# Turned items for blocks 8 to 15 of a factorization tower, with the rows of blocks 1, 4, 5 and 6

## The edit

32 turned items, not 16: blocks 8 to 15 are contracted, and the product takes the gathered rows of blocks 1, 4, 5 and 6. Groups fall from 112 to 96, items stay 128, and the tiles of weights stay 128. The turned items begin at group 33, one for two groups, from group 64 on six for ten; ScalarE sums those before group 64, and from there GpSimd takes every second one. VectorE copies blocks 9 to 15 to `feat`. `z_turned` has a buffer of its own, set to zero by GpSimd at the start. Its transposition into a PSUM slot and the addition by VectorE give way to matmuls that add it into `z_ps`. Loads of the dense inputs and of the first layer's weights come three chunks later, each with a wait.

```diff
-S0 = 10
-NJ = 4
-TURNED = [(j, t) for j in range(NJ) for t in range(BT)]
-GROUPS = [(k, j) for k in range(NK) for j in range(k + k % 2) if k not in range(S0, S0 + 4) or j >= NJ]
+QUAD = [1, 4, 5, 6]
+TURNS = range(8, NK)
+TURNED = [(n, t) for n in range(len(TURNS)) for t in range(BT)]
+GROUPS = [(k, j) for k in range(NK) for j in range(k + k % 2) if k not in TURNS or j not in QUAD]
...
-for g, (k, j) in enumerate(GROUPS):
+ITEMS, ON_POOL = [], []
+POOL_FROM = 64
+due, n = 0, 0
+for g in range(NG):
     ITEMS += [("group", g)]
-    n = (g - FIRST_GROUP[S0 + 3]) // 2
-    if g % 2 == 1 and 0 <= n < len(TURNED):
+    due += 0.6 if g >= POOL_FROM else 0.5
+    ready = n < len(TURNED) and g >= FIRST_GROUP[TURNS[TURNED[n][0]]] + 1
+    if not ready:
+        due = min(due, 1)
+    elif due >= 1 and g < NG - 4:
         ITEMS += [("turned", TURNED[n])]
+        if g >= POOL_FROM and n % 2 == 1:
+            ON_POOL += [TURNED[n]]
+        due, n = due - 1, n + 1
...
-ON_POOL = [TURNED[n] for n in (4, 6, 8, 10, 11, 13, 15)]
...
-W_FROM = 5
+W_FROM = 8
+
+DVE_COPIES = 9
...
+        z_turned = sb("z_turned", [P, BT, 2, P])
...
             def load_z(n):
+                sp.wait_ge(t_made, CHUNK * (W_FROM + n - 1))
                 sp.dma_start(z_sb[:, n, :], dense_z[:, n, :]).then_inc(dense_loaded, 16)
...
         def _(pool):
+            nc.gpsimd.memset(z_turned[:], 0.0).then_inc(z_turned_zeroed, 1)
...
-                if k == S0:
-                    pool.wait_ge(f_transposed, LOOKED_UP[-1] + 1)
-                    nc.gpsimd.memset(z_turned, 0.0).then_inc(z_turned_zeroed, 1)
...
-                for k in range(4, NK):
+                for k in range(4, DVE_COPIES):
                     if i == FIRST_ITEM[k]:
                         copy_fields(k)
...
-            def add_turned_z():
-                dve.wait_ge(z_transposed, 1)
-                nc.vector.tensor_tensor(z_sb[:, 2:4, :], t_ps[:, FILL["turned z", 0] % T_SLOTS, :, :], z_sb[:, 2:4, :],
-                                        ALU.add).then_inc(z_turned_added, 1)
...
                 if g == FIRST_GROUP[k]:
+                    if k >= DVE_COPIES:
+                        dve.wait_ge(f_transposed, k + 1)
+                        dve.wait_ge(f_copied, k)
+                        nc.vector.tensor_copy(feat[:, k, :], fields_at(k)).then_inc(f_copied, 1)
                     dve.wait_ge(f_copied, k + 1)
...
-            def transpose_turned_z():
+            def add_turned_z():
                 pe.wait_ge(turned_on_pool, len(ON_POOL))
                 pe.wait_ge(turned_on_act, len(ON_ACT))
-                slot_free(pe, FILL["turned z", 0])
                 for s in range(2):
                     for t in range(BT):
-                        last = nc.tensor.transpose(t_ps[:, FILL["turned z", 0] % T_SLOTS, s, P * t:P * (t + 1)],
-                                                   z_turned[:, t, s, :], ident[:])
-                last.then_inc(z_transposed, 1)
+                        nc.tensor.matmul(z_ps[:, s, P * t:P * (t + 1)], z_turned[:, t, s, :], ident[:],
+                                         start=False, stop=False)
...
             def contract_turned(x):
-                j, t = x
+                turn, t = x
+                k = TURNS[turn]
                 i = ITEM["turned", x]
+                pe.wait_ge(f_copied, k + 1)
...
-            pe.wait_ge(p_made, NI - 1)
+            pe.wait_ge(p_made, NI - 2)
             for n in (0, 1):
                 sum_h1((0, 1), n)
+            add_turned_z()
             for m in range(m, NG // BATCH_G):
                 sum_batch(m)
-            pe.wait_ge(z_turned_added, 1)
```

More of the change, by code:

```diff
@@ L44 @@
 NT = 2 * NG
-ITEMS = []
-for g, (k, j) in enumerate(GROUPS):
+ITEMS, ON_POOL = [], []
+POOL_FROM = 64
+due, n = 0, 0
+for g in range(NG):
     ITEMS += [("group", g)]
-    n = (g - FIRST_GROUP[S0 + 3]) // 2
-    if g % 2 == 1 and 0 <= n < len(TURNED):
+    due += 0.6 if g >= POOL_FROM else 0.5
[3 more added lines that the diff above has]
+    elif due >= 1 and g < NG - 4:
         ITEMS += [("turned", TURNED[n])]
+        if g >= POOL_FROM and n % 2 == 1:
+            ON_POOL += [TURNED[n]]
+        due, n = due - 1, n + 1
+assert n == len(TURNED), n
 NI = len(ITEMS)
@@ L66 @@
         K_AT[what, at] = sum(4 if w == "turned" else 1 for w, _ in K_AT)
-NP = NG + 4 * NJ
+NP = NG + 4 * len(TURNS)
 CHUNK = 8
@@ L100 @@
     FILLS += [("block", k) for k in range(4, NK) if i == FIRST_ITEM[k]]
-    FILLS += [("turned z", 0)] if i == NI - 1 else []
     FILLS += [("item", i)]
@@ L108, in z_row, with turned_z_row @@
     return 2 * (t // ROUND) + i, 32 * (t % BATCH_T) + t % ROUND // BATCH_T
-def turned_z_row(j, side, f):
-    return 2 + side, 32 * (f // 2) + 32 - 2 * NJ + 2 * j + f % 2
+def turned_z_row(n, side, f):
+    return 2 + side, 32 * (f // 2) + 32 - 2 * len(TURNS) + 2 * n + f % 2
 def tile_pairs(t):
@@ L165, in dlrm_tower @@
         table = [w1_sb[:, 0:2, :], z_sb[:, 0:2, :], z_sb[:, 2:4, :]]
-        z_turned = rest2[:].rearrange("p i w -> p (i w)").rearrange("p (t s m) -> p t s m", t=BT, s=2)
         rest = [w1_sb[:, 2:4, :], w2_sb[:].rearrange("p (i a) n -> p i (a n)", i=2), rest2]
@@ L207, in dlrm_tower @@
         turned_on_act = sem("turned_on_act")
-        z_transposed = sem("z_transposed")
-        z_turned_added = sem("z_turned_added")
         dense_loaded = sem("dense_loaded")
@@ L231, in h1_at @@
         def h1_at(m):
-            return t_ps[:, FILL[("item", NI - 2) if m < 2 else ("turned z", 0)] % T_SLOTS, m % 2, :]
+            return t_ps[:, FILL["item", NI - 3 + m // 2] % T_SLOTS, m % 2, :]
         def h2_at(m):
@@ L241, in slot_free @@
                 what, n = FILLS[fill - T_SLOTS]
-                if what == "turned z":
-                    eng.wait_ge(z_turned_added, 1)
-                elif what == "item":
+                if what == "item":
                     eng.wait_ge(p_made, n + 1)
@@ L314, in _ @@
                 pool.wait_ge(folded, 5 * (n + 1))
-                pairs = tile.rearrange("p (s a b) e -> p s a b e", s=2, a=4)
-                at = 32 - 2 * NJ + 2 * j
-                nc.gpsimd.tensor_tensor(z_turned[:, t, :, :].rearrange("p s (a m) -> p s a m", a=4)[:, :, :, at:at + 2],
+                _, row = turned_z_row(turn, 0, 0)
+                pairs = tile.rearrange("p (s a i) e -> p s a i e", s=2, a=4)
+                nc.gpsimd.tensor_tensor(z_turned[:, t, :, :].rearrange("p s (a m) -> p s a m", a=4)[:, :, :, row:row + 2],
                                         pairs[:, :, :, :, 0], pairs[:, :, :, :, 1], ALU.add).then_inc(turned_on_pool, 1)
@@ L332, in sum_turned @@
                     for f in range(8):
-                        _, row = turned_z_row(j, s, f)
-                        last = nc.scalar.activation(tile[:, 8 * s + f, :], tile[:, 8 * s + f, :], ACT.Copy,
-                                                    accum_out=z_turned[:, t, s, row:row + 1])
+                        _, row = turned_z_row(turn, s, f)
+                        of = tile[:, 8 * s + f, :]
+                        last = nc.scalar.activation(of, of, ACT.Copy, accum_out=z_turned[:, t, s, row:row + 1])
                 last.then_inc(turned_on_act, 1)
@@ L388, in make_z @@
                     dve.wait_ge(dense_loaded, 16 * NZ)
-                else:
-                    dve.wait_ge(z_turned_added, 1)
                 nc.vector.tensor_tensor(z_sb[:, 2 * n:2 * n + 2, :], z_ps[:], z_sb[:, 2 * n:2 * n + 2, :],
                                         ALU.add).then_inc(z_made, 1)
-            def add_turned_z():
-                dve.wait_ge(z_transposed, 1)
-                nc.vector.tensor_tensor(z_sb[:, 2:4, :], t_ps[:, FILL["turned z", 0] % T_SLOTS, :, :], z_sb[:, 2:4, :],
-                                        ALU.add).then_inc(z_turned_added, 1)
             def slot_to_multiply(i):
@@ L411, in multiply_turned @@
             def multiply_turned(x):
-                j, t = x
+                turn, t = x
                 i = ITEM["turned", x]
                 slot_to_multiply(i)
[L415 to L418, removed]
+                n = GATHERED.index(QUAD[0])
+                for k in QUAD:
+                    dve.wait_ge(gathered[GATHERED.index(k)], 128)
                 fields = emb[:, n:n + 4, t:t + 1, :].rearrange("p c o w -> p o c w").broadcast_to([P, 2, 4, 2 * EMBED])
@@ L436, in _ @@
             for i, (what, n) in enumerate(ITEMS):
-                if i == ROUND // 2 + SUM_LAG:
+                if i == ITEM["group", ROUND // 2 - 1] + SUM_LAG + 1:
                     make_z(0)
-                if i == NI - 1:
-                    add_turned_z()
                 if what == "group":
@@ L521, in contract_turned @@
             def contract_turned(x):
-                j, t = x
+                turn, t = x
+                k = TURNS[turn]
                 i = ITEM["turned", x]
+                pe.wait_ge(f_copied, k + 1)
                 slot_free(pe, FILL["item", i])
-                at = K_AT["turned", j]
```

(20 more changed lines are left out.)

## What the kernel has to compute

```python
e = jnp.stack([tbl_f[ids[:, f]] for f in range(32)], axis=1)   # 512 x 32 x 64
p, q = e[:, ROW_IDX], e[:, COL_IDX]                            # 512 x 496 x 64
z = jnp.einsum('bne,hne,bnh->bn', p, kernel, q)                # 512 x 496
h = jnp.concatenate([z, dense_ctx], axis=1)                    # 512 x 512
h = jnp.maximum(h @ W_top1 + b_top1, 0.0)                      # 512 x 512
h = jnp.maximum(h @ W_top2 + b_top2, 0.0)                      # 512 x 256
y = h @ W_top3                                                 # 512 x 1
```

## The kernel as it stood

| | |
|---|---|
| median of three runs | 223.61 us (223.5 to 223.69) |
| profiled execution, its time / its span | 223.85 us / 222.0 us |
| busy: PE, VectorE, ScalarE, GpSimd | 214.0, 172.1, 51.1, 126.2 us |
| contractions of groups, L549 | x1792, 110.6 us busy |
| sums of batches, L569 | x896, 59.5 us busy |
| contractions of turned items, L531 | x256, 17.1 us busy |
| products of groups, L431 / of turned items, L420 | x112, 132.2 us / x16, 19.5 us |
| sums of turned items on ScalarE, L334 | x144, 241 ns, and a read of the accumulator after each |
| gathers, L299 | x104, 101.9 us, mean 980 ns, 31.2 us of issue between them |
| shares of the chain that ended last | PE 58%, POOL 22%, ACT 7%, issue 7%, DMA 3% |

### Its profile

One profiled execution on the slowest core, in us unless ns is written; L12 is line 12 of the kernel. 1 busy time (PEld: TensorE's weight loads), 2 busy tenths in 40 slices (PEclk: granted clock), 3 DMA queues, 4 the chain that ended last, 5 costly groups with the idle time before them and its releaser, 6 DMA issues.

```text
span 222.0 us, 7326 instructions
## 1 busy us (share of the span) xinstructions
PE 214.0 (96%) x3225; PEld 80.0 (36%) x3225; DVE 172.1 (78%) x170; ACT 51.1 (23%) x312; POOL 126.2 (57%) x152
## 2 busy tenths in 40 slices
PE   7899999999897999999999999999999999999994
PEld 3344433333332333333333333323333333433441
DVE  3998477898686888888889989969999999942111
ACT  3312011110101010011010129967545346000101
POOL 4887777777777877777777775051455554100000
PEclk9699999999999999999999999999999999999999
DMA  5603231514134262626262324303021100000000
GB/s 199 227 18 63 85 119 33 122 34 118 32 96 149 33 209 33 212 33 213 34 209 38 115 28 128 94 3 99 3 94 38 62 3 3 0 3 0 0 0 0
DMA packets 7988, 16.56 MB, mean 75 GB/s; under 512 B 2571, under 2 KB 2703, under 8 KB 7958
## 3 DMA queue, kind: packets, MB, share of 16 engines
q1 hardware_dynamic: 4630, 12.69, 17.4%
q0 software_dynamic: 3328, 3.41, 7.9%
HBM read 16.10 MB, written 0.00 MB: 73 GB/s over the span
## 4 chain that ended last, share of the span: by engine, by line
PE 58%; POOL 22%; ACT 7%; issue 7%; DMA 3%; DVE 1%; DVEq 0%; ACTq 0%
PE t_ps L549 28%; POOL emb L299 22%; PE z_ps L569 14%; ACT prod L334 7%; PE t_ps L603 6%; PE t_ps L531 4%; PE t_ps L623 3%; DMA emb<-tbl,ids_sb 2%; PE t_ps L501 2%; DMA ids_sb<-ids 1%; DVE prod L431 1%; DVE prod L420 1%; PE t_ps L511 0%; DVE prod L452 0%; ACT feat L325 0%
## 5 line engine op out<-in xcount | busy, mean ns | idle before, releaser
L431 DVE TENSOR_TENSOR prod<-t_ps,feat 128x1024 f32<-128x1024 f32 x112 | 132.2, 1218 | 23.6 <-PE t_ps L549 21.6
L299 POOL DMA_INDIRECT emb<-tbl,ids_sb x104 | 101.9, 980 | 32.4 <-issue 31.2
L549 PE MATMUL t_ps<-feat,k_sb 64*32 64x512 f32 x1792 | 110.6, 591 | 0.3 <-DVE prod L431 0.3
L569 PE MATMUL z_ps<-prod,ones_at 64*32 64x512 f32 x896 | 59.5, 589 | 0.0
L549 PEld LDWEIGHTS t_ps<-feat,k_sb 64*32 64x32 f32 x1792 | 32.1, 106 | 57.8 <-issue 45.2
L334 ACT ACTIVATE prod<-prod 128x64 f32<-128x64 f32 x144 | 34.5, 241 | 21.4 <-DVE prod L420 21.4
L312 POOL TENSOR_TENSOR prod<-prod 128x512 f32<-128x512 f32 (+4 forms) x35 | 21.4, 611 | 29.4 <-DVE prod L420 27.3
L325 ACT ACTIVATE feat<-t_ps 128x512 f32<-128x512 f32 x13 | 7.8, 596 | 97.2 <-PE t_ps L501 86.8
L569 PEld LDWEIGHTS z_ps<-prod,ones_at 64*32 64x32 f32 x896 | 17.2, 107 | 30.9 <-issue 26.8
L334 ACT ACTIVATION_READ_ACCUMULATOR prod<-prod 128x1 f32 x144 | 26.9, 187 | 0.0
L420 DVE TENSOR_TENSOR prod<-t_ps,emb 128x1024 f32<-128x1024 f32 x16 | 19.5, 1218 | 0.6 <-PE t_ps L531 0.6
(11 more groups left out here) (46 smaller groups left out, 62.2 us busy)
## 6 DMA issues: line engine op xcount, KB each, us to landing
k_sb<-k_tiles SPq DMA_DIRECT2D x16, 512.0 KB, 4.1
emb<-tbl,ids_sb POOLq DMA_INDIRECT x104, 2.9
z_sb<-short_tables SPq DMA_DIRECT2D x2, 512.0 KB, 4.8
z_sb<-dense_z SPq DMA_DIRECT2D x4, 256.0 KB
w_sb<-w SPq DMA_DIRECT2D x4, 256.0 KB
w_sb<-short_tables SPq DMA_DIRECT2D x1, 512.0 KB, 3.5
w_sb<-w SPq DMA_DIRECT2D x1, 512.0 KB
ids_sb<-ids SPq DMA_DIRECT2D x1, 64.0 KB, 1.9
```

The lines of the kernel that those rows point to most:

```text
L299: pool.indirect_dma_start(emb[:, n, t, EMBED * i:EMBED * (i + 1)], None, tables[f], bass.IndirectOffsetOnAxis(ap=ids_sb[:, t, f:f + 1], ax ...
L431: nc.vector.tensor_tensor(prod[:, i % P_SLOTS, :, :], t_ps[:, FILL["item", i] % T_SLOTS, :, :], row_fields, ALU.mult).then_inc(p_made, 1)
L549: last = nc.tensor.matmul(t_ps[a:a + 32, FILL["item", i] % T_SLOTS, side, :], k_sb[at, K_AT["group", g], a:a + 32], feat[at, x, :], start= ...
L569: last = nc.tensor.matmul(z_ps[a:a + 32, i, :], ones_at[half, 31 - at:63 - at], prod[half, ITEM["group", g] % P_SLOTS, side, :], start=(at ...
```

## On the chip

New time over old: 0.9887, so faster.

The changed kernel takes 220.76 us (median, 220.73 to 220.91) against 223.65 us: 2.9 us less. The ratio on record is 0.9887 with a 95% interval of 0.9863 to 0.991, that is 2.0 to 3.1 us less; the ratio of the two medians, 0.9871, lies within. Its profiled execution took 220.76 us, its span is 219.0 us (222.0 us before). The forecast was 217.9 us, so 5.7 us less, range 215.8 to 220.8 us: the time lies just inside the slow end of the range, and half of the forecast gain came. A difference under 2% counts as "same", an outcome to which the forecast gave 3 in 100.

The account below looks back on a forecast made before the run. TensorE and VectorE were taken to share the limit from about 71 us on. Terms: -6.9 (batches) + 0.7 (turned z) - 1.0 (gathers, net) + 1.5 (stalls) = -5.7 us, giving 217.9 us, 8 in 10 between 215.8 and 220.8 us.

Parts of the forecast that it names:

- Eight batches fewer, 6.9 us: Behind block 8: 16 further groups become turned items, so eight batches of sums at 0.86 us leave TensorE, 6.9 us less.
- Turned z, 0.7 us lost: Transposes of turned z (1.02 us) and a VectorE addition give way to eight f32 matmuls put at 1.7 us: 0.7 us lost.
- The gathers, 1.0 us gained net: At blocks 8 and 9: freeing block 8's gathers from later loads, net of TensorE's wait for block 9, gains 1.0 us.
- up to 1.5 us gained from later loads: At block 8: later loads of z and W no longer meet its gathers, which may return up to 1.5 us.
- 1 to 2 us of waiting for block 9: Block 8 lasts about 8 us against 10 us of gathering for block 9, so TensorE waits perhaps 1 to 2 us.
- Stalls between TensorE and VectorE, 1.5 us: From block 9 on: both engines need about 107 us with three slots between them, costing 1 to 2 us, entered as 1.5.
- ScalarE's sums, hidden by the slots: Over sixteen turned items, 3.93 us each against TensorE's 3.43 us, ScalarE falls some 6 us behind; eight product slots hide most.

## Afterwards

### Why the direction was right and the size was wrong

**The main cause of the outcome.** The forecast was 5.7 us less, and 2.9 us less was measured (3.0 us in the spans of the profiled executions). Sixteen more turned items, whose sums run on ScalarE and GpSimd, take eight batches of sums from TensorE, 8 x 0.86 = 6.9 us of its time, and the new way to add turned z costs it 0.8 us. Of the 6.1 us that remain, 3.0 us arrive. The larger part of what is missing is lost to VectorE: from block 9 on it now has 108.0 us of work (90 products at 1.131 us, seven copies at 0.72 us, one addition) against 106.2 us on TensorE, and with three PSUM slots between them, which TensorE fills and VectorE empties, TensorE needs 111.1 us. That is 4.9 us above its count, where the kernel before was 2.3 us above. 1.4 us of the difference is lost at one place, where VectorE's one addition of z stands ahead of a product for which TensorE waits; the same addition cost TensorE nothing before, when VectorE had idle time. With half of every product of groups and turned items from block 9 on left out, the 4.9 us fell to 2.4 us; with only the turned products halved, to 3.5 us. The smaller part, 0.45 us, is lost ahead of block 9, which can't start before its gathers have landed; 0.2 us of it was there before any gather was waited for.

**Eight batches fewer, 6.9 us.** Right: 128 matmul instructions fewer in the sums, at the same 0.86 us for sixteen.

**Turned z, 0.7 us lost.** Right, though no row stood behind its 1.7 us for the matmuls: the eight f32 matmuls take 1.78 us in the chain where the transposes took 1.02 us, and the last part of the kernel grows by 1.84 us.

**The gathers, 1.0 us gained net.** Wrong, and the step that failed most: 1.4 us of the miss of 2.7 us. The term does not follow from its own two figures, either: up to 1.5 us gained from later loads, less 1 to 2 us of waiting for block 9, is between 0.5 us gained and 0.5 us lost. The forecast counted the removal of three units ahead of block 9 in full and added a gain from the later loads. Block 8 did start 0.94 us sooner, but TensorE then stood idle for 1.33 us ahead of block 9, whose start moved by 2.12 us and not by 3.6 us: 0.45 us lost in place of 1.0 us gained, a miss of 1.4 us. The forecast did name this wait, at 1 to 2 us, and its size was right; it set it against a gain that the same wait takes back. A start is the later of the two, the gathers or the work, and not a sum of gains and waits. With four gathers taken from GpSimd and plain loads in their place, the waits at blocks 7, 8 and 9 were gone, block 9 started at 76.67 us and the kernel took 218.0 us. With the loads put back to their old place it took 220.91 us and block 8 started as early, at 69.59 us: the later loads gave nothing that can be measured, and the 0.94 us at block 8 did not hang on them.

**Stalls between TensorE and VectorE, 1.5 us.** The other step that failed, under-sized: 2.6 us more than before, a miss of 1.1 us. The forecast counted both engines at about 107 us, which was near (106.2 and 108.0 us). It counted the addition of z as 1.1 us of VectorE's work and not as a place where TensorE loses 1.4 us. It also left out that VectorE stands idle for 0.4 us ahead of most copies, because in the program it first waits for the contraction of the block's first group, and that the second group of a block waits 0.2 us for the copy. No run moved the copy ahead of that wait or the addition of z to another place, or tried more PSUM slots, so what these would give back is not shown.

The sum with measured terms is -6.9 + 0.8 + 0.45 + 2.6 = -3.0 us (before rounding), the difference of the spans (222.0 and 219.0 us). It closes by the way in which the terms were read; what tests them is the runs with fewer gathers and with halved products.

**ScalarE's sums, hidden by the slots.** Right in the changed kernel: its list of waits has none of VectorE or TensorE for ScalarE's sums. (The forecast had ScalarE fall some 6 us behind over sixteen items; its own figures, 3.93 against 3.43 us for each, make it 8 us.) But up to group 64 ScalarE has no room left: from 76.7 to 142.4 us it is busy for 64.2 of 65.7 us. With the copies of blocks 9 to 15 given back to it the kernel took 237.3 us, and TensorE waited 13.2 us for five copies. So the copies on VectorE, which cost it 5 us of work, are what makes the change pay at all with the sums divided in this way.

The Trainium skill, in "VectorE: DVE Perf Modes", section "The TRN2 errata", has a VectorE operation out of PSUM, where no faster mode applies, at 120 cycles and one for each column at 0.96 GHz. An estimate from it is 1.19 us for 1024 columns and 0.66 us for 512. The trace has 1.22 and 0.69 us for one, and 1.13 and 0.72 us from one start to the next. The measured steps decide here, as the two engines differ by 0.04 us in a period of 3.4 us.

The Trainium skill, in "Perfetto Trace Analysis", section "Identifying the Most-Contended Engine", warns that busy time of matmuls is a bad measure of how near the limit TensorE is. This case agrees: TensorE is at 96% in both kernels, and what it loses behind block 9 above its own count more than doubles.

### What to carry to other kernels

When work is taken from the busiest engine, count the next one over the same stretch, with its step from start to start and every copy and idle piece at the seams. Where the two counts come within a few per cent and few buffers stand between them, the gain shrinks to less than the difference. Look then at single operations too, which cost nothing while their engine has slack: one addition of 1.1 us cost TensorE 1.4 us here. Where a stretch begins with data that arrives at a fixed pace, take the later of arrival and work. Savings ahead of it are worth only what the arrival allows. And before an engine is filled with long work, look at which short operations of others queue behind it.

### What was not expected of the hardware

A long wait of TensorE can cost twice. In the profiled execution with the loads put back, TensorE stood idle for 2.51 us ahead of block 9. From 83 to 85 us its granted clock was then 0.50, the lower level of 1.2 GHz, and the contraction of a turned item, begun at 82.28 us, took 2.00 us in place of 1.06 us. From the transposes of block 9 to those of block 10 it was 12.75 us, against 11.44 us in the changed kernel: 1.3 us lost to the clock, on top of 1.2 us by which block 9 was late. This execution took 223.22 us, where the four others of that kernel took 220.56 to 221.11 us. TensorE's busy time in windows of that trace (PE busy, PEclk, DMA share, GB/s):

```profile
81.00:83.00 2.00, 2.00 (x27) 0.73 0.14 30
83.00:85.00 2.00, 2.00 (x32) 0.50 0.15 40
85.00:87.00 2.00, 2.00 (x48) 0.92 0.08 17
```

With the copies on ScalarE TensorE had five waits for them. After those of 1.97 and 3.44 us the clock fell (0.51 between 85 and 88 us, 0.55 between 132 and 135 us), and after those of 2.16, 2.97 and 2.69 us it stayed at 1.00, so the length of the wait alone does not say whether it falls. In the changed kernel, whose longest wait at a block is 1.33 us, the clock stays at 1.00 there. The Trainium skill tells in "TensorE: Matmul & The Clock Gate", section "Part 1: The HAM clock gate", that the engine's clock is granted by how busy it has lately been, which agrees with these rows.
